# The beginning of a feed-forward kernel, put in another order

**Profile.** How to read it: one execution, slowest core, us unless ns; L and a number is a source line. 1 busy time by engine, 2 the same in 40 slices (tenths; PEclk the granted TensorE clock), 3 DMA queues, 4 the chain that set the end, 5 groups by cost and what they waited for, 6 DMA issues and landing times.

```text
span 243.0 us, 4137 instructions
## 1 busy us (share of the span) xinstructions
PE 237.2 (98%) x1384; PEld 231.3 (95%) x1384; DVE 176.8 (73%) x440; ACT 104.9 (43%) x229; POOL 9.1 (4%) x27
## 2 busy tenths in 40 slices
PE   7999999999999999999999999999999999999994
PEld 5899999989999999999999999999999999999993
DVE  1896848559999987886757865885758865885754
ACT  3858487756525334343054323343055223443120
POOL 4000014300000000000000000000000000000000
PEclk9999999999999999999999999999999999999999
DMA  6999937406260242048200770047200870055013
GB/s 168 398 403 315 409 115 256 186 9 252 113 232 3 93 138 119 0 142 261 117 0 0 260 260 0 0 154 255 109 3 0 273 246 0 1 162 185 3 55 118
DMA packets 12173, 35.31 MB, mean 145 GB/s; under 512 B 2560, under 2 KB 2944, under 8 KB 12160
## 3 DMA queue, kind: packets, MB, share of 16 engines
q1 hardware_dynamic: 12160, 35.15, 41.1%
HBM read 26.73 MB, written 8.39 MB: 145 GB/s over the span
## 4 chain that ended last, share of the span: by engine, by line
PE 81%; DVE 8%; DMA 6%; ACT 2%; issue 1%; DVEq 0%
PE z_ps L1345 8%; PE z_ps L1347 8%; PE z_ps L1346 8%; DMA w_nat<-wn_in 4%; PE z_ps L1322 3%; PE s_ps L1322 3%; PE s_ps L1346 3%; PE s_ps L1345 3%; PE z_ps L1321 3%; PE z_ps L1323 3%; PE s_ps L1321 3%; PE s_ps L1323 3%; PE s_ps L1347 3%; PE z_ps L1150 2%; PE z_ps L1151 2%; PE o_ps L1173 2%
## 5 line engine op out<-in xcount | busy, mean ns | idle before, releaser
L1150 PE MATMUL z_ps<-w_hi,xt_hi 128*128 128x366 f32 (+1 forms) x88 | 30.2, 344 | 0.0
L1151 PE MATMUL z_ps<-w_lo,xt_hi 128*128 128x366 f32 (+1 forms) x88 | 29.3, 333 | 0.0
L1152 PE MATMUL z_ps<-w_hi,xt_lo 128*128 128x366 f32 (+1 forms) x88 | 29.2, 332 | 0.0
L617 ACT ACTIVATE s_hi<-s_raw 128x512 fp32r<-128x512 f32 x24 | 15.0, 629 | 18.9 <-DVE s_raw L963 18.3
L967 DVE TENSOR_TENSOR s_lo<-s_raw,s_hi 128x512 fp32r<-128x512 f32 x24 | 16.1, 688 | 4.5 <-ACT s_hi L617 4.2
L613 ACT ACTIVATE z_hi<-z_ps 128x364 fp32r<-128x364 f32 (+1 forms) x12 | 5.7, 476 | 27.7 <-PE z_ps L1347 21.8
L1150 PEld LDWEIGHTS z_ps<-w_hi,xt_hi 128*128 128x128 f32 x88 | 16.9, 192 | 0.3 <-issue 0.2
L1151 PEld LDWEIGHTS z_ps<-w_lo,xt_hi 128*128 128x128 f32 x88 | 16.9, 192 | 0.2 <-issue 0.2
L1152 PEld LDWEIGHTS z_ps<-w_hi,xt_lo 128*128 128x128 f32 x88 | 16.8, 191 | 0.0
L1044 DVE TENSOR_TENSOR u<-u,z_ps 128x366 f32<-128x366 f32 x18 | 9.6, 533 | 9.5 <-PE z_ps L1347 9.5
L972 DVE TENSOR_TENSOR xt_lo<-xt_raw,xt_hi 128x1024 fp32r<-128x1024 f32 x11 | 13.4, 1221 | 3.6 <-ACT xt_hi L621 3.6
(11 more groups left out here) (233 smaller groups left out, 667.7 us busy)
## 6 DMA issues: line engine op xcount, KB each, us to landing
x_nat<-x_in SPq DMA_DIRECT2D x16, 512.0 KB, 4.5
xt_raw<-xt_in SPq DMA_DIRECT2D x14, 512.0 KB, 4.1
out<-out_sb SPq DMA_DIRECT2D x14, 512.0 KB, 2.9
w_nat<-wn_in SPq DMA_DIRECT2D x8, 512.0 KB, 5.7
w_raw<-wext_in SPq DMA_DIRECT2D x8, 366.0 KB, 8.9
w_raw<-wext_in SPq DMA_DIRECT2D x4, 364.0 KB, 5.9
xt_raw<-xt_in SPq DMA_DIRECT2D x4, 256.0 KB, 5.3
out<-out_sb SPq DMA_DIRECT2D x2, 329.0 KB, 2.6
```

The lines of the kernel that those rows point to most:

```text
L617: nc.scalar.activation(s_hi[n][:, :], s_raw[n % 2 if n != 4 else 1][:, :], ACT.Copy).then_inc(s_hi_ready, 1)
L1150: nc.tensor.matmul(dst, hi, w_cols(w_hi, g, k), start=(k == 0), stop=False)
L1151: nc.tensor.matmul(dst, hi, w_cols(w_lo, g, k), start=False, stop=False)
L1152: last = nc.tensor.matmul(dst, lo, w_cols(w_hi, g, k), start=False, stop=(k == KC - 1))
```

**Old kernel.**

- time, median of 3 executions: 242.6 us (242.49 to 242.86)
- span of the profiled execution: 243.0 us
- TensorE (PE) busy: 237.2 us, 98%
- VectorE (DVE) busy: 176.8 us, 73%
- ScalarE (ACT) busy: 104.9 us, 43%
- PE waits: for the constants of the dummies / for the network's load: 1.1 us / 0.4 us
- last of the 48 products of `first_z` followed by: agg products at 19.45 us

**Reference program.**

```python
def cond(x, emb, W0, b0, W1, b1, W2, b2, weight, bias_k):
    h = gelu(emb @ W0 + b0); h = gelu(h @ W1 + b1)
    att = softmax(h @ W2 + b2)
    agg_w = einsum("bk,koi->boi", att, weight[..., 0])
    return einsum("boi,bih->boh", agg_w, x) + (att @ bias_k)[:, :, None]
def ffn(xf, W_base, gate_W, A, B):
    return xf @ W_base.T + moe_lora(xf, gate_W, A, B)
out = x + ffn(cond(x, emb, ...), W_base, gate_W, A, B)   # x: 32 x 64 x 1024, float32
```

**Patch.** The network's load goes behind the first pieces of weights and inputs. TensorE runs ten dummies in one row, then the first products, with the network's layers between them; a product of `first_z` does the matmuls on the high part of the weights first and waits for the low part after them. VectorE rounds pieces 0 and 1, ScalarE the others; ScalarE's and VectorE's orders follow.

```diff
 # sync (DMA issues)
-            sp.dma_start(par[:, 0:C_MLP], small[:, 0:C_MLP]).then_inc(mlp_loaded, 16)
             load_x01(0, 0)
             load_w(0)
             load_x01(1, 0)
+            sp.dma_start(par[:, 0:C_MLP], small[:, 0:C_MLP]).then_inc(mlp_loaded, 16)
             load_w(1)
 # ScalarE
             nc.scalar.preload_act_table(ACT.Gelu)
+            x1_high(0)
             act.wait_ge(mlp_loaded, 16)
-            for layer, at in ((0, C_B0), (1, C_B1)):
...
+            gelu(0, C_B0)
+            x1_high(1)
+            gelu(1, C_B1)
+            w_high(2)
             nc.scalar.preload_act_table(ACT.Exp)
-            x1_high(0)
-            w_high(1)
             act.wait_ge(att_step, 1)
...
-            x1_high(1)
-            for n in range(2, 2 * PER_G):
+            for n in range(3, 2 * PER_G):
                 w_high(n)
 # VectorE
+            w_high(0)
             w_low(0)
             dve.wait_ge(x1_hi_ready, 1)
             x_low(1, 0)
-            dve.wait_ge(mlp_mm, 3)
-            nc.vector.tensor_reduce(att_max[:, 0:1], ...)
+            w_high(1)
             w_low(1)
             x0_high(1)
             x_low(0, 1)
             dve.wait_ge(x_hi_ready, 1)
             x_low(1, 1)
+            dve.wait_ge(mlp_mm, 3)
+            nc.vector.tensor_reduce(att_max[:, 0:1], ...)
+            w_low(2)
             dve.wait_ge(att_exped, 1)
...
-            w_low(2)
             w_low(3)
 # TensorE
+            def first_z(t, q):
+                dst = z_at(t, 0)[:, 0:WIDTH[0]]
+                pe.wait_ge(x01_lo_ready, 1 + t + 2 * (q // 2))
+                pe.wait_ge(w0_hi_ready if q < 2 else w_hi_ready, q + 1 if q < 2 else q - 1)
+                for k in range(PC * q, PC * (q + 1)):
+                    nc.tensor.matmul(dst, xt_hi[...], w_cols(w_hi, 0, k), ...)
+                    nc.tensor.matmul(dst, xt_lo[...], w_cols(w_hi, 0, k), ...)
+                pe.wait_ge(w_lo_ready, q + 1)
+                for k in range(PC * q, PC * (q + 1)):
+                    last = nc.tensor.matmul(dst, xt_hi[...], w_cols(w_lo, 0, k), ...)
...
             pe.wait_ge(ones_ready, 1)
-            warm(5)
+            warm(WARM)          # 10
+            first_z(0, 0)
             pe.wait_ge(mlp_loaded, 16)
-            # layer 1, warm(1), layer 2, warm(2), layer 3, warm(4)
+            mlp_layer(0, C_W0, par[:, C_EMB:C_EMB + BATCH])
+            first_z(1, 0)
+            pe.wait_ge(mlp_g, 1)
+            mlp_layer(1, C_W1, act_g[:, 0, :])
+            first_z(0, 1)
+            # layer 3 (waits for mlp_g 2)
-            first_z(0, 0)
-            first_z(1, 0)
-            first_z(0, 1)
+            first_z(1, 1)
+            first_z(0, 2)
+            first_z(1, 2)
             pe.wait_ge(att_step, 3)
             # att_mm
-            first_z(1, 1)
-            first_z(0, 2)
-            first_z(1, 2)
             first_z(0, 3)
```

More of the change, by code:

```diff
@@ L74 @@
 PER_G = KC // PC
+WARM = 10
 def build(nc, x, xt, wext, wn, bt, small, out):
@@ L554, in ratio_exp, with gelu @@
                                      scale=-1.0).then_inc(ratio_ready, 1)
-            nc.scalar.preload_act_table(ACT.Gelu)
-            act.wait_ge(mlp_loaded, 16)
-            for layer, at in ((0, C_B0), (1, C_B1)):
+            def gelu(layer, at):
                 act.wait_ge(mlp_mm, layer + 1)
@@ L561, in _ @@
                                      bias=par[:, at:at + 1]).then_inc(mlp_g, 1)
+            nc.scalar.preload_act_table(ACT.Gelu)
+            x1_high(0)
+            act.wait_ge(mlp_loaded, 16)
+            gelu(0, C_B0)
+            x1_high(1)
+            gelu(1, C_B1)
+            w_high(2)
             nc.scalar.preload_act_table(ACT.Exp)
-            x1_high(0)
-            w_high(1)
             act.wait_ge(att_step, 1)
@@ L718, in w_low @@
             def w_low(n):
-                dve.wait_ge(w0_hi_ready if n == 0 else w_hi_ready, max(n, 1))
+                dve.wait_ge(w0_hi_ready if n < 2 else w_hi_ready, n + 1 if n < 2 else n - 1)
                 nc.vector.tensor_tensor(piece(w_lo, n), piece(w_raw, n), piece(w_hi, n).bitcast(F32),
@@ L862, in x0_high, with w_high @@
                 dve.wait_ge(x0_hi_ready, half + 1)
+            def w_high(n):
+                dve.wait_ge(w_loaded[n], 16)
+                nc.vector.tensor_copy(piece(w_hi, n), piece(w_raw, n)).then_inc(w0_hi_ready, 1)
             x0_high(0)
             x_low(0, 0)
-            dve.wait_ge(w_loaded[0], 16)
-            nc.vector.tensor_copy(piece(w_hi, 0), piece(w_raw, 0)).then_inc(w0_hi_ready, 1)
+            w_high(0)
             w_low(0)
@@ L871, in _ @@
             x_low(1, 0)
-            dve.wait_ge(mlp_mm, 3)
-            nc.vector.tensor_reduce(att_max[:, 0:1], s_ps[0:BATCH, 64:64 + K], AX.X, ALU.max,
-                                    negate=True).then_inc(att_step, 1)
+            w_high(1)
             w_low(1)
@@ L879, in _ @@
             x_low(1, 1)
+            dve.wait_ge(mlp_mm, 3)
+            nc.vector.tensor_reduce(att_max[:, 0:1], s_ps[0:BATCH, 64:64 + K], AX.X, ALU.max,
+                                    negate=True).then_inc(att_step, 1)
+            w_low(2)
             dve.wait_ge(att_exped, 1)
@@ L1230, in warm, with mlp_layer @@
                                      start=True, stop=True)
+            def mlp_layer(layer, at, x_in):
+                nc.tensor.matmul(s_ps[:, BATCH * layer:BATCH * (layer + 1)], par[:, at:at + HID], x_in,
+                                 start=True, stop=True).then_inc(mlp_mm, 1)
+            def first_z(t, q):
[3 more added lines that the diff above has]
+                for k in range(PC * q, PC * (q + 1)):
+                    nc.tensor.matmul(dst, xt_hi[:, t, k * P:(k + 1) * P], w_cols(w_hi, 0, k),
+                                     start=(k == 0), stop=False)
+                    nc.tensor.matmul(dst, xt_lo[:, t, k * P:(k + 1) * P], w_cols(w_hi, 0, k), start=False, stop=False)
+                pe.wait_ge(w_lo_ready, q + 1)
+                for k in range(PC * q, PC * (q + 1)):
+                    last = nc.tensor.matmul(dst, xt_hi[:, t, k * P:(k + 1) * P], w_cols(w_lo, 0, k),
+                                            start=False, stop=(k == KC - 1))
+                if q == PER_G - 1:
+                    last.then_inc(z_done, 1)
             pe.wait_ge(ones_ready, 1)
-            warm(5)
+            warm(WARM)
+            first_z(0, 0)
             pe.wait_ge(mlp_loaded, 16)
-            nc.tensor.matmul(s_ps[:, 0:BATCH], par[:, C_W0:C_W0 + HID], par[:, C_EMB:C_EMB + BATCH],
-                             start=True, stop=True).then_inc(mlp_mm, 1)
-            warm(1)
+            mlp_layer(0, C_W0, par[:, C_EMB:C_EMB + BATCH])
+            first_z(1, 0)
             pe.wait_ge(mlp_g, 1)
-            nc.tensor.matmul(s_ps[:, BATCH:2 * BATCH], par[:, C_W1:C_W1 + HID], act_g[:, 0, :],
-                             start=True, stop=True).then_inc(mlp_mm, 1)
-            warm(2)
+            mlp_layer(1, C_W1, act_g[:, 0, :])
+            first_z(0, 1)
             pe.wait_ge(mlp_g, 2)
```

**Outcome.** The kernel now needs 0.57% less time.

The changed kernel takes 241.54 us (241.05 to 241.94, 5 executions), the kernel before in the same session 242.86 (242.49 to 243.11). The ratio is 0.9943, 95% interval 0.9924 to 0.9962: faster by 0.6%, about 1.3 us. The forecast was 240.0 us: the side and the range held, and the forecast gain of 2.6 us was about twice the measured one. Two executions among the experiments took far longer than all others, 257.35 us of the kernel before and 586.0 us with the network's load first again; the ratios leave them out.

A forecast was written before the change was run, and what follows sets the result against it. TensorE was taken to bound the start: first product at 6.2 us plus 10.6 us (products 8.0, network 1.1, attention 0.7, waits 0.8) gives 16.8 against 19.45, a 2.6 us gain, hence 240.0 us, range 239.2 to 241.9.

The forecast's parts named there:

- the forecast gain of 2.6 us: Kernel's beginning: 48 first products and network done at 16.8 us against 19.45 us before, a gain of 2.6 us.
- against 19.45 us before: End of the beginning in the kernel before, read from its profile, against which the forecast set 16.8 us.
- its sum for the new beginning (16.8 us): Beginning on TensorE: first product at 6.2 us plus 10.6 us of products, network, attention products and waits.
- expected at 6.2 us: First weights rounded by about 6.2 us, so the first product starts some 2.7 us earlier than 8.95 us.
- the load's place at the head of the issues: Head of the DMA queue: the network's load holds it 0.45 us; moving it lets the first weights be rounded earlier.
- The row of ten dummies: TensorE before the products: unbroken dummies end by about 5.4 us and raise the clock about when the products begin.
- instead of 10.6 us: First product to the beginning's end: 48 products 8.0 us, network 1.1, two attention products 0.7, waits for rounded pieces 0.8.
- The way to slower that was named: Hole between dummies and first product keeps the low clock through 48 products: 22.4 us, 3 us late, 245.5 us; slower 0.04.
- The gain of the beginning: From the first products to the kernel's end: the 2.6 us gained early should be carried through by the rest.
- a clock that rises only at 12 us: First products: clock rises as late as before, ten more products slow at 0.135 us each, about 0.7 us gain left.
- the clock decides: First products: the clock level sets their spacing, 0.30 us at 1.2 GHz or 0.16 to 0.17 us at 2.4 GHz.

**Why the forecast had the side right and the gain twice too large.**

**The main cause of the measured gain.** The change starts the aggregation, the stage behind the 48 first products, 0.9 to 1.2 us earlier, because the products begin earlier, at the fast pace, and no longer stop for the attention weights. In two repeats of the kernel before the first product starts at 8.17 and 7.41 us and the aggregation at 17.78 and 17.84, in two executions of the changed kernel at 5.59 and 5.97 and at 16.64 and 16.84; the spans are 240.6 and 240.5 against 239.4 and 239.6 us. That is nearly all of the measured gain: 1.3 us, ratio 0.9943 (0.9924 to 0.9962), and 0.9945 in a second session.

**The step that failed: "against 19.45 us before".** The forecast took its sum for the new beginning (16.8 us) from the single trace of before, where the aggregation starts at 19.45 us. That execution was a late one, by 1.6 to 1.7 us there: its network's load took 3.2 us to land instead of 2.4, so that the first layer waited 0.41 us for it and ran at 4.01 us (at 3.40 in a repeat), its first product started at 8.95 instead of 8.17 us, and its products stayed at 0.30 us from start to start (the 1.2 GHz level) until 12.25 us instead of 9.4. Eleven such steps from 8.95 to 12.25 us are 3.30 us instead of 1.84 at 0.167 us; the repeat's four slow steps are 1.20 us instead of 0.67. The difference of the two excesses, 0.93 us, and the 0.78 us of the later start make 1.71 us, about the 1.67 us between 19.45 and 17.78. The same execution lost 0.9 us more further on (one transpose at 73.83 us against 71.25, 2.58 us late), which is why its span of 243.0 us lies 2.4 us above the repeats' 240.6. With 17.8 us in place of 19.45 the forecast's own sum gives a gain of 1.0 us. Timeline of PE in the late execution, then the transpose in a repeat:

```profile
4.01 0.64 PE L1236 MATMUL s_ps<-par 128*128 128x32 f32 x2 [0.41 <-DMA par<-small_in]
...
73.83 0.33 PE L1190 MATMUL t_ps<-ident_r,lora_split 128*128 128x128 f32 x1 [0.29 <-DVE lora_split L791]
```

```profile
71.25 0.33 PE L1190 MATMUL t_ps<-ident_r,lora_split 128*128 128x128 f32 x1
```

**What held.** The first product was expected at 6.2 us and started at 5.59 and 5.97. Ahead of it, the first weights began to be rounded at 4.91 and 5.28 us against 5.69 and 5.77 in the repeats; the forecast had put the load's place at the head of the issues at 0.45 us and a little more. The row of ten dummies was expected to raise the clock about when the products begin; in both traces the products were 0.17 us apart (the 2.4 GHz level) from the second step on. The aggregation was expected at 16.8 us and started at 16.64 and 16.84; that this fits so closely is partly luck, as the first product came 0.2 to 0.6 us earlier than in the sum and the way from it to the aggregation took 11.05 and 10.87 us instead of 10.6. The way to slower that was named, an idle hole behind the dummies that keeps the low clock through all 48 products at 245.5 us, did not come: the hole was 0 and 0.97 us in the two traces, and the clock was up behind it. The gain of the beginning did carry to the end: the spans differ by 0.9 to 1.2 us, as the aggregation's starts do.

**A sum that does not come out.** For a clock that rises only at 12 us the forecast charged ten more slow products at 0.135 us each and said that about 0.7 us would be left. Ten times 0.135 us from 2.6 leaves 1.25 us. In the two traces of the changed kernel the clock was not late; with only five dummies it rose at about 10.7 us, and nothing of the gain was left (ratio to the kernel before 1.0015).

**An early clock was worth nothing to the old order.** In one repeat of the kernel before the clock rose at about 5 us, in the other at 9.4, and the aggregation started at 17.84 and 17.78 us. The forecast said that the clock decides; in the old order a rise earlier than 9.4 us changed nothing. With the early clock TensorE waited 0.66 us for the low parts of the weights and 0.70 us for the attention weights, because the attention's transpose stood in its queue behind 18 of the 48 products; it ran at 11.88 us and the other 30 products followed at 0.167 us. The changed order puts the transpose behind 36 products, at 13.68 us; the products no longer stop for it, and by 11.88 us 25 or 26 of them have begun against 18: seven or eight times 0.167 us, 1.2 to 1.3 us, is about the gain.

**The parts need one another.** With the network's load put back at the head of the issues the aggregation started at 17.70 us and the time was level with before (ratio 1.0013). With five dummies in the row instead of ten it started at 18.01 us and the time was again level (1.0015): the products began at 5.58 us but at 0.30 us steps until about 10.7, so in the new order the clock does count. With the network put back ahead of the products, behind the row of ten, it started at 19.29 us and the kernel took 243.95 us, slower than before: the clock had risen and fell again at about 9.9 us. Each start time here is of one trace, each ratio against the kernel before on the same chip. The Trainium skill, page "TensorE: Matmul & The Clock Gate", Part 1, says that the point at which the clock rises is "run-variable" for one and the same kernel. The traces agree: 12.25, 9.4 and about 5 us in three executions of the kernel before.

What stays open: why the network's load landed late in the late execution, and what cost it the 0.9 us further on. It was traced once, and no run was made for it; but long executions are no exception in the kernel before, as 8 of its 65 executions in the repeats and beside the experiments have spans of 242.0 to 243.0 us. The order on VectorE and ScalarE, the low parts behind the high ones and the transpose's place behind 36 products were not put back one by one, so their shares of the gain are not shown; the last is argued from the waits above.

**What to carry to other kernels.**

Before a trace serves as the baseline of a sum, compare its span with the times: a span of 243.0 us beside times of 242.49 to 242.86, where other executions have a span 1.7 us under their time, is an execution that must not be subtracted from; take a second trace. At a kernel's start, dummies, load order and the order of products work together: dummies paid here when their row reached close to the first real product and the data were there, and small dependent matmuls that leave TensorE waiting did better between large products. Ten dummies, the later load and the network between the products gained 1.3 us together, and with any one of the three put back nothing was left.

**What the runs showed of the hardware that was not expected.**

In these traces the granted clock of the profile's rows does not show the low level before its first rise: in the first trace of before it reads 1.00 from 9 to 12 us while matmuls of 364 columns start 0.30 us apart, the pace of the 1.2 GHz level. One of the three stretches (PE, PEld, DVE, ACT, POOL busy us with counts, then granted clock, DMA share, GB/s):

```profile
9.00:10.00 1.00, 1.00 (x5) 1.00 (x4) 1.00 (x2) 0.73 (x3) 0.00 (x0) 1.00 1.05 419
```

It reads 0.50 when the clock falls back later, as with the network put ahead of the products, at the same 0.30 us. At the start the spacing of the matmuls is the clock's record.

A clock that is up can fall among busy products. With the network put ahead, two microseconds at 0.35 and 0.47 busy behind the row of ten dummies were followed by the fall of the clock at about 9.9 us, 1.3 us after the products had begun, and TensorE had been fully busy again since 8.60. That those two microseconds are the cause is argued from the order of events; no run varied them alone. One hole of 0.97 us in the changed kernel, and one of 1.63 us with the network's load put back at the head of the issues, were followed by products about 0.17 us apart and by no fall among them.
